# The gated bias of a feed-forward as a one-row f32 matmul that opens the accumulation, in place of an addition on GpSimd

## What was changed

The GpSimd addition and its semaphore go. Instead, the accumulation in fo_ps opens with a matmul of one row in: a row of the constant 1/256, taken from the table of the inverse transform, as weights, and as moving data the first row of the gated bias, which GpSimd multiplies once by 256. Both are f32. The wait for that row is made once, at the first unit.

```diff
+        scaled_ones = inv_hi[0:1, EVEN:EVEN + P].bitcast(F32)
...
                     if at(j, 0):
                         pe.wait_ge(prep_lo, 2 * KD)
+                        pe.wait_ge(gbias_ready, 2)
+                    for q in range(2):
+                        mm(fo_ps[:, q, :], scaled_ones, gbias[0:1, q * HALF:(q + 1) * HALF], start=True, stop=False)
                     for k in range(KD):
                         if k % 4 == 0:
                             pe.wait_ge(ft_hi, 2 * j + k // 4 + 1)
                         for wt in (w_hi, w_lo):
                             for q in range(2):
                                 mm(fo_ps[:, q, :], xT_hi[:, k, :], wt[:, k, q * HALF:(q + 1) * HALF],
-                                   start=(k == 0 and wt is w_hi), stop=False)
+                                   start=False, stop=False)
...
-                    dve.wait_ge(gb_added, j + 1)
                     dve.wait_ge(f_full, j + 1)
...
-            def gated_bias(b, r, j):
-                pool.wait_ge(xhat_done, j + 1)
-                ptt(x_tile(b, r), x_tile(b, r), gbias[:, :], ALU.add).then_inc(gb_added, 1)
...
-                if live(j, UNITS):
-                    b, r = (i - 2, 1) if s == 0 else (i - 1, 0)
-                    gated_bias(b, r, j)
...
                     ptt(gbias[:, :], gbias[:, :], g_t[:, 1:2].broadcast_to((P, D)), ALU.mult).then_inc(gbias_ready, 1)
                     pool.wait_ge(gbias_ready, 1)
+                    ptt(gbias[0:1, :], gbias[0:1, :], steps[0:1, 0:1].broadcast_to((1, D)), ALU.mult
+                        ).then_inc(gbias_ready, 1)
```

More of the change, by code:

```diff
@@ L216, in build @@
         rs_step = [sem("rs1_step"), sem("rs2_step")]
-        qhat_done, q_fold, kv_fold, xhat_done, gb_added = (sem(n) for n in ("qhat_done", "q_fold", "kv_fold",
-                                                                           "xhat_done", "gb_added"))
+        qhat_done, q_fold, kv_fold, xhat_done = (sem(n) for n in ("qhat_done", "q_fold", "kv_fold", "xhat_done"))
         act_turns, dve_turns, sp_turns = (sem(n) for n in ("act_turns", "dve_turns", "sp_turns"))
```

## The program it belongs to

```python
x = x + jnp.tanh(g_xattn[0]) * autocorrelation(_layernorm(x), ctx_4096, ctx_4096)
x = x + jnp.tanh(g_ffn[0]) * ffn(_layernorm(x), W, b, A, B, probs)

def autocorrelation(Q, K, V):       # 8 heads, L = 256, topk = 11
    corr = ifft(fft(q) * conj(fft(k))).real
    w, idx = top_k(corr, topk)      # softmax over the 11
    out = sum of w[i] * v[min(idx[i] + pos, L - 1)] over i

def ffn(x, W, b, A, B, probs):
    out = einsum('bsd,od->bso', x, W) + b
    h = einsum('bsd,erd->bser', x, A)
    return out + einsum('bser,e,eor->bso', h, probs, B)
```

## The kernel as it stood

| what | before |
|---|---|
| time, median of 3 | 679.05 us (677.65 to 680.17) |
| profiled execution, first to last instruction | 677.4 us |
| PE busy | 559.1 us (83%), 2272 instructions |
| DVE busy | 533.7 us (79%) |
| POOL busy | 417.1 us (62%) |
| ACT busy | 363.7 us (54%) |
| mean granted TensorE clock | 0.947 |
| L416, w_hi and w_lo | 82.8 and 81.3 us, 256 each, 405 and 399 ns |
| L932, POOL, gated bias | 38.0 us, 16 of 2377 ns; idle before it 9.2 us, for ACT xhat |
| L905, POOL, rest of the values | 50.4 us, 16 of 3148 ns; idle before it 26.3 us, for ACT KV_r |
| L482, PE, scores | idle before it 40.6 us, for DVE QX_r L855 |
| L455, PE, inverse transform | idle before it 25.2 us, of which 19.3 for DVE xr L838 |

### Profiler output for the unedited kernel

The page is one execution under the profiler, slowest core; times in us unless marked ns, Lnnn a source line. Parts: engine busy times, 40 slices in busy tenths (PEclk is TensorE's granted clock), DMA queues, the critical chain, the costliest instruction groups (busy, mean ns, idle before and its releaser), DMA issues. The chain is left out here.

```text
span 677.4 us, 7729 instructions
## 1 busy us (share of the span) xinstructions
PE 559.1 (83%) x2272; PEld 398.9 (59%) x2272; DVE 533.7 (79%) x756; ACT 363.7 (54%) x613; POOL 417.1 (62%) x293
## 2 busy tenths in 40 slices
PE   0877989588797979988898979787989889889696
PEld 0443646366576656756666766655766657666475
DVE  1259498998989898989798989899898979896301
ACT  4677465755467555764475537655576455433120
POOL 0777678587656948586738674795758573522320
PEclk9989879799999998999798989999999979899979
DMA  8810011102010211003100211030100000000001
GB/s 293 346 62 1 32 62 34 60 0 95 32 62 32 73 54 62 31 2 122 62 0 31 93 35 58 31 93 31 62 31 31 31 0 32 0 32 0 31 1 62
DMA packets 8484, 37.26 MB, mean 55 GB/s; under 512 B 1425, under 2 KB 1425, under 8 KB 6417
## 3 DMA queue, kind: packets, MB, share of 16 engines
q1 hardware_dynamic: 7904, 37.03, 15.0%
q10 hardware_dynamic: 560, 0.00, 0.0%
HBM read 28.64 MB, written 8.39 MB: 55 GB/s over the span
## 5 line engine op out<-in xcount | busy, mean ns | idle before, releaser
L969 POOL TENSOR_TENSOR WX_r<-WX,WX_r 128x1024 fp32r<-128x1024 f32 x32 | 90.4, 2846 | 90.3 <-ACT WX_r L651 90.3
L416 PE MATMUL fo_ps<-w_hi,xT_r 128*128 128x512 f32 x256 | 82.8, 405 | 0.6 <-DVE xr L838 0.6
L416 PE MATMUL fo_ps<-w_lo,xT_r 128*128 128x512 f32 x256 | 81.3, 399 | 0.0
L482 PE MATMUL c_ps<-inv_hi,QX_r 128*128 128x256 f32 x128 | 46.2, 361 | 40.6 <-DVE QX_r L855 40.6
L455 PE MATMUL fo_ps<-WX_r,inv_hi 128*128 128x512 f32 x128 | 53.3, 417 | 25.2 <-DVE xr L838 19.3
L905 POOL TENSOR_TENSOR KV_r<-KV,KV_r 128x1024 fp32r<-128x1024 f32 x16 | 50.4, 3148 | 26.3 <-ACT KV_r L518 26.3
L635 ACT ACTIVATE prob<-corr,exp_bias 128x256 f32<-128x256 f32 x64 | 27.4, 498 | 67.6 <-DVE exp_bias L807 67.6
L389 PE MATMUL xw_ps<-WX,tab 128*128 128x512 f32 x128 | 61.7, 605 | 2.2 <-ACT WX L592 2.2
L803 DVE TENSOR_TENSOR WX<-V,WX 128x2048 f32<-128x2048 f32 x16 | 62.8, 3928 | 0.1
L423 PE MATMUL fo_ps<-w_hi,xT_r 128*128 128x512 f32 x256 | 62.3, 395 | 0.0
L482 PEld LDWEIGHTS c_ps<-inv_hi,QX_r 128*128 128x128 f32 x128 | 32.5, 254 | 48.1 <-DVE QX_r L855 31.0
(11 more groups left out here) (117 smaller groups left out, 1485.2 us busy)
## 6 DMA issues: line engine op xcount, KB each, us to landing
xr<-in_x SPq DMA_DIRECT2D x8, 1024.0 KB, 6.9
vt<-in_ctx SPq DMA_DIRECT2D x8, 1024.0 KB, 4.8
out<-xr SPq DMA_DIRECT2D x16, 512.0 KB, 2.7
vl<-in_v_last SPq DMA_DIRECT2D x8, 512.0 KB, 4.4
WX<-in_W SPq DMA_DIRECT2D x4, 512.0 KB, 15.5
xr<-in_B SPq DMA_DIRECT2D x1, 1024.0 KB, 9.0
xr<-in_W SPq DMA_DIRECT2D x2, 512.0 KB, 18.5
xT<-in_W SPq DMA_DIRECT2D x2, 512.0 KB, 18.8
```

The costliest lines, as they stand in the source:

```text
L416: mm(fo_ps[:, q, :], xT_hi[:, k, :], wt[:, k, q * HALF:(q + 1) * HALF], start=(k == 0 and wt is w_hi), stop=False)
L482: mm(ps, hi, inv_hi[:, basis], start=(part == 0), stop=False)
L969: ptt(WX_r[:, 4 * a:4 * a + 4:2, :], WX[:, 4 * a:4 * a + 4:2, :], WX_r[:, 4 * a + 1:4 * a + 4:2, :].bitcast(F32), ALU.subtract).then_inc(o ...
```

## On the chip

About level: a run takes 0.43% more time than it did.

The kernel takes 681.78 us (680.9 to 682.83) against 678.54 us for the one before: a ratio of 1.0043, interval 1.0026 to 1.006. It is slower by 3.2 us, where 8.5 us were forecast. The profiled execution took 681.1 us, its span 679.2 us.

The account below looks back on a forecast made before the run. VectorE was taken to pace the loop, TensorE only the drain. Loop leakage (1 to 4 us), drain (5.7 us) and first unit (up to 1.9 us) made about 8.5 us on 679.05: 687.0 us, range 682.5 to 692.0.

Parts of the forecast that it names:

- GpSimd gives next to nothing back: On GpSimd: removing 16 additions of 2.4 us returns next to nothing, since it still waits 26.3 us for ScalarE's rounded values.
- The strongest way to the other side: In the loop: GpSimd delivers sooner and meets VectorE's large operations less; half a microsecond per unit, about 678 us; faster 0.06.
- One row costs as much as 128: On TensorE, each unit: one-row matmuls cost as much as 128-row ones, the columns being the same; 1.9 us per unit.
- The slack: In the 13 loop units: 1.6 us of slack absorbs most of 1.9 us; 0.1 to 0.3 us each leaks, 1 to 4 us.
- The drain: In the last three units, TensorE-bound: nothing absorbs the matmuls, three times 1.9 us, 5.7 us.
- the first unit: At the kernel's first unit, said to have also waited for the product (L423): may add up to 1.9 us.

## Looking back

### Why the prediction was wrong

The forecast was 687.0 us (682.5 to 692.0); the measured 681.78 lies below its range. That the kernel became slower, and by only a few microseconds, is luck: two terms, one of about -20 us that the forecast put at next to nothing and one of about +17 us that it left out, nearly cancel.

**The main cause.** Taking the addition off GpSimd was worth 20.3 us: with it left out and nothing put in its place the kernel took 659.08 us against 679.39. Doing the same with one-row matmuls cost 22.7 us on top of that (681.78). Of these 5.8 us remain with 128 rows in, the same columns and type, where the kernel took 664.87 us; the other 16.9 us come with the single row. In the profiles, whose spans are 15.4 us apart, 13.4 us of it lie in the 13 slots of the loop, 3.8 us in the drain (the last two units), and the start went the other way by 1.8 us. The loop had seven more stretches, of some 3.5 us each, in which TensorE's granted clock was at half, and each made its slot 1.9 us longer. Four of the seven stretches follow directly on one-row matmuls; the other three lie in the scores, and how the one row leads to these is not shown. The split holds for this order of the steps: with the addition put back beside the one-row matmuls the kernel took about 691 us, so there the addition cost some 9 us, not 20.

**"GpSimd gives next to nothing back" failed.** The forecast expected next to nothing from 38 us less work on GpSimd, because GpSimd stood idle for 26.3 us before it made the rest of the values, a sum over two kinds of slot. That idle time belonged to 10 of the 16 units. In the other kind of slot the rest of the values started directly behind the addition, 1.55 us into a long product of VectorE with both inputs in SBUF (the memory on the chip that the engines read), took 4.44 us in place of 2.4, and the tiny VectorE operation behind that product stood for 2.33 us in place of 0.15, in 6 units 13.0 us in all. The row that would have told it is that of the tiny operation in the kernel before, 1038 ns on average for 4 elements a partition, though its median is 176 (ns min, median and max, first and last start):

```profile
L807 DVE SCALAR_TENSOR_TENSOR exp_bias<-log_sum,top x16: 150/176/2334, 56.6 to 598.6; 128x4 f32<-128x4 f32 x16
```

This delay stands on the queue of the engine that paces the loop.

The Trainium skill, page "SBUF — State Buffer", section "Who interferes with whom", says that a VectorE instruction with two inputs in SBUF contends with a GpSimd instruction that reads SBUF, that the ports they share are an exclusive lock, and that the order of issue decides which of the two blocks. The traces agree: the product, 2.28 us where GpSimd did nothing beside it, took 4.25 when GpSimd had started 0.29 us ahead of it and was at work for 2.39 us, and ended 2.15 us after GpSimd; when GpSimd started behind the product, GpSimd took 4.44. So the long product still waits for GpSimd in nearly every slot of the kernel after; what left with the addition is the second wait, that of the tiny operation.

**The strongest way to the other side was near the right mechanism, and far too small.** The prediction named sooner values and fewer meetings of GpSimd with VectorE's large operations, and priced that at half a microsecond for each loop unit and 678 us in all. It was a meeting, but the time was lost in a small operation and not in the large ones: without addition and matmuls VectorE's long product took 63.9 us in all, where it took 62.8 before. In that kernel the loop's 13 slots fell from 459.2 to 440.9 us, which is 1.4 us each.

**"One row costs as much as 128" was right for the matmul and wrong for the kernel.** Two matmuls, four records, took 1.95 us with one row and 1.96 with 128 in the last unit. The Trainium skill, page "TensorE: Matmul & The Clock Gate", section "Why this matters for your kernels", says for a single matmul that 32 rows in take as long as 128; this trace has the same for one row. But behind one-row matmuls that began at the full clock, the granted clock was 0.50 to 0.55 for 3 to 4 us of the product in 4 of the loop's 13 slots and in the last unit; with 128 rows it stayed at 1.00 in that place in every one of them. In all, the loop had 34 us at half clock with one row and 10 with 128. Why the clock fell in these slots and not in the others is open.

**The slack came out right in sum, for matmuls that leave the clock alone.** The prediction let 0.1 to 0.3 us of 1.9 us leak through in each loop unit. With 128 rows the 13 slots took 442.3 us against 440.9 without any, which is 0.1 us each. In part that is luck: VectorE was idle for 0.7 us more in each slot and busy for 0.6 us less, and why its own work became shorter was not tested. With one row the slots took 455.7 us, which is 1.1 us each. VectorE's wait for the product shows only part of this, 46.6 us in 16 units with one row and 38.0 in 16 with 128, where it was 24.4 us in 4 before; another 7.1 us stand where VectorE waits for the next unit's transformed values (11.7 and 4.6 us).

**The drain came near by luck.** Forecast were 5.7 us for the last three units, 1.9 us of matmuls in each. From VectorE's add of the product in the third to last unit to the end, which holds two of the three, the time grew by 6.8 us, from 45.9 to 52.7; with the third unit, from the add at 604.10 before and 599.45 after, it grew by about 6.5. With 128 rows it was 48.9 us, and 44.8 without matmuls: 4.1 us of columns, about two units' worth, and 3.8 us more for the clock.

**One row was misread.** The forecast allowed up to 1.9 us because the first unit was said to have waited for the product too. The four waits of the kernel before, 24.4 us, are those of the last four units; the earliest is this one:

```profile
604.10 1.22 DVE L838 TENSOR_TENSOR xr<-xr,fo_ps 128x1024 f32<-128x1024 f32 x1 [0.61 <-PE fo_ps L423]
```

Up to its first add the kernel after was not longer but 1.5 us shorter, 170.8 us in place of 172.3.

**What stays open.** How the 20 us of the addition divide: VectorE's busy time explains 12.8, and the other 7.5 are idle time, 6.0 of them before the top-k, which waits for the scores; scores at half clock came less often (37 us of the loop at half clock before, 17 without the addition), but that this shortened the wait was not tested. Why scores are at half clock in some slots and not in others was not settled, nor whether the clock behind the opening matmuls goes by the number of rows or by the values in them. Another place for the addition was tried once, behind VectorE's long products: it took 689.75 us against 677.25, so the old place is not alone at fault; whether some place is free was not found. In that run too the engines met: three VectorE operations grew from 910, 1344 and 1262 to 2125, 1977 and 1787 ns.

### What to carry to other kernels

Before calling work on GpSimd free because GpSimd idles, compare the minimum, median and maximum of VectorE's small operations: here one that took 2.33 us where its median is 0.18 marked a meeting of the two engines, and it cost the engine that paces the loop. Idle time summed over slots of two kinds says nothing about the kind that has none. Work put on TensorE is priced by its columns only if the granted clock behind it is what it was: here matmuls with one row in were as short as full ones, and yet some of them were followed by others at half speed, so look at the clock of the windows behind every one of them, and try it with all rows.

### What was not expected of the hardware

Two f32 matmuls of one row in, 1.9 us long, were followed in a slot of the loop by 3.8 us at a granted clock of 0.55 though TensorE had not been idle; this happened in 4 of 13 slots, and in none with 128 rows in. In the last unit but one, behind a wait of 6.2 us, the clock stayed at 0.50 through 3.8 us of one-row matmuls and 3.5 us more, 7.3 us, where with 128 rows it was back after 3.5 us. With 128 rows, filled from the same tiles, the kernel was 16.9 us faster.

VectorE and GpSimd took turns for whole operations: a VectorE product of 2.28 us took 4.25 us when a GpSimd subtraction of 2.39 us had started 0.29 us ahead of it.
